# Softmax denominators inverted on GpSimd, and rows of maxima moved by transfers from strided query tiles

## What was changed

The transpose on TensorE and the copy on ScalarE are gone. A query tile now holds every fourth column of the 512 queries, so that partition p of the maxima has the queries 4p to 4p+3, and SP moves each f16 part straight from GpSimd's tile into a row of `queries` (128 pieces of 8 bytes). These transfers now stand ahead of those of the sums. The reciprocal on VectorE is replaced by an integer first guess and four Newton steps on GpSimd. The first calls of each engine's list drop the arguments that are gone, and their part of the diff is left out below. The slots of `st` are indexed by the key tile alone.

```diff
--- before.py
+++ after.py
@@ -33,13 +33,13 @@
 KCHUNK = 1024
 NKC = S // KCHUNK
 CHUNKS = QT * NKC
-ITEMS = KT + 1
-AUX_ITEM = KT // 2
 BATCH = 4
 NBATCH = KT // BATCH
 PV_AT = 1
 LATE = 2
 PBUFS = 16
+INV_MAGIC = float(0x7ef31200)
+INV_STEPS = 4
 STBUFS = 3
 VCOL = 2 * D
 GROUPS = P // VCOL
@@ -73,17 +73,7 @@
 
 def item_base(step):
 
-    return 1 + ITEMS * step
-
-
-def aux_item(step):
-
-    return 0 if isinstance(step, int) and step == -1 else item_base(step) + AUX_ITEM
-
-
-def exp_item(step, j):
-
-    return j if isinstance(step, int) and step == UNITS - 1 else j + (1 if j >= AUX_ITEM else 0)
+    return KT * step
 
 
 def build(nc, x, w_qk, w_vr, b_qk, b_vr, w_out, b_out, w1, b1, w2, b2,
@@ -160,11 +150,11 @@
         shift_back = sb("shift_back", [P, QT])
         shift_rest = sb("shift_rest", [P, QT])
         max_parts = sb("max_parts", [P, SHIFTS * QT], F16)
-        max_rows = sb("max_rows", [SHIFTS * QT, 2, P], F16)
         o_in = sb("o_in", [P, 2, GROUPS, QW])
         o_pairs = sb("o_pairs", [P, 2, 2, QW])
         o_sum = sb("o_sum", [P, 2, QW])
         inv_sum = sb("inv_sum", [P, QW])
+        inv_rest = sb("inv_rest", [P, QW])
         o_out = sb("o_out", [P, QW])
         wqk_sb = sb("wqk_sb", [P, KH, 2 * E])
         wvr_sb = sb("wvr_sb", [P, KH, E + N_EXPERTS])
@@ -382,14 +372,12 @@
                     if not first:
                         wait_alone(sp, st_full, item_base(s), sp_turns)
                         load_unit(s + 1, 1 - t, LOW, b_loaded[1 - t])
+                    wait_alone(sp, parts_ready, s + 2, sp_turns)
+                    for n in range(SHIFTS):
+                        sp.dma_start(queries[SHIFT_AT + n:SHIFT_AT + n + 1, 1 - t, :],
+                                     max_parts[:, n * QT:(n + 1) * QT]).then_inc(b_loaded[1 - t], 16)
                     if sums:
                         load_sums(s)
-
-                    wait_alone(sp, st_taken, aux_item(s) + 1, sp_turns)
-                    for n in range(SHIFTS):
-                        sp.dma_start(queries[SHIFT_AT + n:SHIFT_AT + n + 1, 1 - t, :].rearrange("a (q c) -> a q c", q=QT),
-                                     max_rows[n * QT:(n + 1) * QT, 1 - t, :]).then_inc(b_loaded[1 - t], 16)
-                    if sums:
                         store_rows(s)
 
             step(-1, 1, first=True, sums=False)
@@ -508,14 +496,13 @@
                 else:
                     wait_alone(pe, sem_, value, pe_turns)
 
-            def score_slot(n):
-
-                pe_wait(st_taken, n - STBUFS + 1)
+            def score_slot(n, j):
+
+                pe_wait(st_taken, n - (STBUFS - 1 if j >= KT % STBUFS else KT % STBUFS - 1))
 
             def exp_scores(s, t, j):
-                item = exp_item(s, j)
-                score_slot(item_base(s) + item)
-                nc.tensor.matmul(st[:, (1 + item) % STBUFS, :], keys[LOW:LOW_END, t, j * P:(j + 1) * P],
+                score_slot(item_base(s) + j, j)
+                nc.tensor.matmul(st[:, j % STBUFS, :], keys[LOW:LOW_END, t, j * P:(j + 1) * P],
                                  queries[LOW:LOW_END, t, :], start=True, stop=True).then_inc(st_full, 1)
 
             def max_scores(s, t, j):
@@ -524,24 +511,16 @@
                 if half == 0:
                     pe_wait(ring_free, CHUNKS * (s + 2) + c - 1)
                 qt, kc = c // NKC, c % NKC
-                ins = nc.tensor.matmul(ring[:, c % 2, half, :], queries[0:SPLIT_ROWS, t, qt * P:(qt + 1) * P],
+                ins = nc.tensor.matmul(ring[:, c % 2, half, :], queries[0:SPLIT_ROWS, t, qt:QB:QT],
                                        keys[0:SPLIT_ROWS, t, kc * KCHUNK + half * 512:kc * KCHUNK + (half + 1) * 512],
                                        start=True, stop=True)
                 if half:
                     ins.then_inc(ring_full, 1)
 
-            def turn_maxima(s):
-
-                slot = 0 if isinstance(s, int) and s == -1 else (1 + AUX_ITEM) % STBUFS
-                score_slot(aux_item(s))
-                pe_wait(parts_ready, s + 2)
-                nc.tensor.transpose(st[:, slot, 0:P // 2].bitcast(F16)[0:SHIFTS * QT, 0:P],
-                                    max_parts[:, :], identh[:, :]).then_inc(st_full, 1)
-
             def pv_batch(s, t, b, half):
 
                 if half == 0:
-                    pe_wait(st_taken, item_base(s) + exp_item(s, BATCH * (b + 1) - 1) + 1)
+                    pe_wait(st_taken, item_base(s) + BATCH * (b + 1))
                     if b == 0:
                         wait(pe, ranks_copied, 1)
                         pe_wait(pv_copied, s)
@@ -554,7 +533,7 @@
                 if half:
                     last.then_inc(pv_done, 1)
 
-            def step(i, t, maxima=True, exp=True, prev=True, turn=True):
+            def step(i, t, maxima=True, exp=True, prev=True):
 
                 s = 2 * i + t
                 if maxima:
@@ -562,8 +541,6 @@
                 if exp:
                     pe_wait(b_loaded[t], B_LOADS * (i + 1))
                 for j in range(KT):
-                    if j == AUX_ITEM and turn:
-                        turn_maxima(s)
                     if exp:
                         exp_scores(s, t, j)
                     if maxima:
...
@@ -695,35 +672,22 @@
                 wait(act, sums_loaded, O_LOADS * (s - 1))
                 nc.scalar.activation(pv_sb[:, :], pv[:, :], ACT.Copy).then_inc(pv_copied, 1)
 
-            def copy_maxima(s, t):
-
-                wait(act, st_full, aux_item(s) + 1)
-                if not (isinstance(s, int) and s < 1):
-                    wait(act, b_loaded[1 - t], B_LOADS * ((s + 1) >> 1))
-                slot = 0 if isinstance(s, int) and s == -1 else (1 + AUX_ITEM) % STBUFS
-                nc.scalar.activation(max_rows[:, 1 - t, :], st[:, slot, 0:P // 2].bitcast(F16)[0:SHIFTS * QT, 0:P],
-                                     ACT.Copy).then_inc(st_taken, 1)
-
-            def step(i, t, prev=True, turn=True):
+            def step(i, t, prev=True):
                 s = 2 * i + t
                 for j in range(KT):
-                    if j == AUX_ITEM and turn:
-                        copy_maxima(s, t)
-                    item = exp_item(s, j)
-                    wait(act, st_full, item_base(s) + item + 1)
+                    wait(act, st_full, item_base(s) + j + 1)
                     wait(act, pv_done, NBATCH * s + j // BATCH + 1 - PBUFS // BATCH)
-                    nc.scalar.activation(probs[:, j % PBUFS, :], st[:, (1 + item) % STBUFS, :], ACT.Exp, scale=0.25).then_inc(st_taken, 1)
+                    nc.scalar.activation(probs[:, j % PBUFS, :], st[:, j % STBUFS, :], ACT.Exp, scale=0.25).then_inc(st_taken, 1)
                     if j == BATCH + PV_AT + 2 and prev:
                         copy_pv(s)
 
-            copy_maxima(-1, 1)
             step(0, 0, prev=False)
             step(0, 1)
             with act.Fori(1, 63) as i:
                 step(i, 0)
                 step(i, 1)
             step(63, 0)
-            step(63, 1, turn=False)
+            step(63, 1)
             copy_pv(128)
 
             def expert_step(i, t):
@@ -838,25 +802,18 @@
                                         ring[:, c % 2, :, :].rearrange("p a b -> p (a b)"),
                                         axis=X_AXIS, op=ALU.max).then_inc(ring_free, 1)
 
-            def invert(s):
-
-                wait(dve, o_summed, s)
-                nc.vector.reciprocal(inv_sum[:, :], o_sum[:, 1, :]).then_inc(inv_ready, 1)
-
             def negate(u, t):
 
                 wait(dve, ring_free, CHUNKS * (u + 1))
                 nc.vector.tensor_reduce(neg_max[:, t, :], chunk_max[:, t, :, :], axis=X_AXIS, op=ALU.max, negate=True).then_inc(neg_ready, 1)
 
-            def step(i, t, sums=True, between={}):
+            def step(i, t, between={}):
 
                 u = 2 * i + t + 2
                 wait(dve, neg_ready, u - 1)
                 for c in range(CHUNKS):
                     if c in between:
                         between[c]()
-                    if c == CHUNKS - 2 and sums:
-                        invert(u - 2)
                     max_chunk(u, t, c)
                     if c == 0 and not (isinstance(u, int) and u == 0):
                         negate(u - 1, 1 - t)
...
@@ -969,6 +924,7 @@
 
                 u = 2 * i + t + 1
                 wait_alone(pool, neg_ready, u + 1, pool_turns)
+                wait_alone(pool, b_loaded[t], B_LOADS * (i + 1), pool_turns)
                 nm = neg_max[:, 1 - t, :]
                 p = [max_parts[:, n * QT:(n + 1) * QT] for n in range(SHIFTS)]
                 nc.gpsimd.tensor_scalar(p[0], nm, 1 / SHIFT_SCALE[0], 1.0, ALU.mult, ALU.mult).then_inc(pool_own, 1)
@@ -986,6 +942,20 @@
                 if sums:
                     scale(u - 1)
 
+            def invert(s):
+
+                done = (1 + 3 * INV_STEPS) * (s - 1) + 1
+                total = o_sum[:, 1, :]
```

(24 more changed lines are left out.)

## The program it belongs to

```python
xn = layernorm(x)                                    # (1, 4096, 256)
q, k, v = split(xn @ Wqkv + bqkv)                    # 16 heads of 16
attn = softmax(einsum('bqhd,bkhd->bhqk', q, k) / 4)  # 4096 x 4096 per head
a = einsum('bhqk,bkhd->bqhd', attn, v) @ Wout + bout
e = argmax(xn @ wr + br)                             # one of 8 experts per token
f = gelu(xn @ w1[e] + b1[e]) @ w2[e] + b2[e]
return x + a + f
```

## Baseline

| what | value |
|---|---|
| TensorE, VectorE, ScalarE, GpSimd busy in the span | 2884.2, 2541.8, 2404.2, 582.0 us |
| the same between 1000 and 2000 us | 970.1, 977.9, 922.2, 194.6 us |
| reciprocal on VectorE (line 844), 128x64 | 128 times, 546 ns each |
| transpose of the maxima (line 538) | 219 ns each |
| ScalarE's copy of them (line 704) | 128 times, 262 ns each |
| GpSimd's second addition of sums (line 994), 128x128 | 454 ns each |
| GpSimd's copy of values (line 966), 128x512 | 610 ns each |

### Its profile

How to read it: one execution, slowest core, us unless ns; L and a number is a source line. 1 busy time by engine, 2 the same in 40 slices (tenths; PEclk the granted TensorE clock), 3 DMA queues, 4 the chain that set the end, 5 groups by cost and what they waited for, 6 DMA issues and landing times.

```text
span 3031.0 us, 99113 instructions
## 1 busy us (share of the span) xinstructions
PE 2884.2 (95%) x26738; PEld 1159.7 (38%) x26738; DVE 2541.8 (84%) x2663; ACT 2404.2 (79%) x4626; POOL 582.0 (19%) x1530
## 2 busy tenths in 40 slices
PE   6989999999999999999999999999999999889998
PEld 4413333333333333333333333333333333278887
DVE  5699999999999999999999999999999999321111
ACT  5269999999999999999999999999999999712221
POOL 0012222222222222222111111111111111112231
PEclk9879999999999999999999999999999999999999
DMA  5313333333333333333322222222222223355553
GB/s 188 88 36 62 62 62 60 59 62 61 59 63 62 63 63 63 63 63 62 63 62 62 62 62 61 62 61 58 62 62 59 61 62 62 80 210 205 199 218 122
DMA packets 258493, 246.61 MB, mean 81 GB/s; under 512 B 196882, under 2 KB 234008, under 8 KB 240280
## 3 DMA queue, kind: packets, MB, share of 16 engines
q1 hardware_dynamic: 251546, 229.89, 33.5%
q0 software_dynamic: 6912, 16.28, 1.4%
HBM read 186.77 MB, written 27.04 MB: 71 GB/s over the span
## 4 chain that ended last, share of the span: by engine, by line
PE 84%; issue 5%; ACT 4%; DVE 3%; POOL 1%; SPq 1%; DMA 1%; POOLq 0%; ACTq 0%; DVEq 0%
PE pv L552 35%; PE st L518 31%; PE ring L625 5%; PE st L636 5%; PE ring L527 3%; ACT big L715 3%; DVE chunk_max L837 2%; PE ring L487 2%; ACT pv_sb L696 1%; POOL v_unit L966 1%; PE st L460 1%; SPq L363 0%; PE st L614 0%; DVE stats L776 0%; PE ring L470 0%
## 5 line engine op out<-in xcount | busy, mean ns | idle before, releaser
L837 DVE TENSOR_REDUCE chunk_max<-ring 128x1 f32<-128x1024 f32 x2048 | 2355.4, 1215 | 54.4 <-PE ring L527 42.6
L715 ACT ACTIVATE big<-st 128x512 f32<-128x512 f32 x4096 | 2196.9, 595 | 207.1 <-PE st L518 150.8
L552 PE MATMUL pv<-big,v_unit 128*32 128x256 f32 x16384 | 1310.8, 392 | 61.4 <-POOL v_unit L966 33.7
L518 PE MATMUL st<-queries,keys 51*128 51x512 f16 x4096 | 1289.3, 381 | 9.6 <-issue 6.5
L527 PE MATMUL ring<-keys,queries 48*128 48x512 f16 x4096 | 1265.5, 385 | 13.9 <-DVE chunk_max L837 11.8
L518 PEld LDWEIGHTS st<-queries,keys 51*128 51x128 f16 x4096 | 344.0, 93 | 946.9 <-issue 858.1
L552 PEld LDWEIGHTS pv<-big,v_unit 128*32 128x32 f32 x16384 | 326.6, 108 | 679.6 <-issue 666.7
L527 PEld LDWEIGHTS ring<-keys,queries 48*128 48x128 f16 x4096 | 356.0, 93 | 89.3 <-DVE chunk_max L837 42.4
L992 POOL TENSOR_TENSOR o_pairs<-o_in 128x256 f32<-128x256 f32 x128 | 93.3, 729 | 1041.6 <-DMA o_in<-pv_sb 1041.6
L736 ACT ACTIVATE big<-ring,b_sb 128x256 f32<-128x256 f32 x184 | 77.0, 470 | 241.3 <-PE ring L625 241.3
L625 PE MATMUL ring<-big,v_all 128*128 128x256 f32 x736 | 164.4, 382 | 0.8 <-DVE big L926 0.8
(11 more groups left out here) (99 smaller groups left out, 869.6 us busy)
## 6 DMA issues: line engine op xcount, KB each, us to landing
keys<-k_parts SPq DMA_DIRECT2D x256, 256.0 KB
v_all<-w SPq DMA_DIRECT2D x46, 1024.0 KB, 6.8
keys<-k_parts SPq DMA_DIRECT2D x256, 128.0 KB
o_in<-pv_sb SPq DMA_DIRECT2D x1024, 32.0 KB, 2.2
queries<-q_parts SPq DMA_DIRECT2D x256, 32.0 KB
queries<-max_rows SPq DMA_DIRECT2D x384, 1.0 KB
x_sb<-x SPq DMA_DIRECT2D x4, 1024.0 KB, 9.6
token_rows<-wide SPq DMA_DIRECT2D x4, 1024.0 KB, 4.6
```

Source lines behind the costliest of these rows:

```text
L518: nc.tensor.matmul(st[:, (1 + item) % STBUFS, :], keys[LOW:LOW_END, t, j * P:(j + 1) * P], queries[LOW:LOW_END, t, :], start=True, stop=Tr ...
L552: last = nc.tensor.matmul(pv[c:c + VCOL, lo:hi], v_unit[:, t, j, :], probs[:, j % PBUFS, lo:hi], start=(j < 4 and half == 0), stop=(j >= K ...
L715: nc.scalar.activation(probs[:, j % PBUFS, :], st[:, (1 + item) % STBUFS, :], ACT.Exp, scale=0.25).then_inc(st_taken, 1)
L837: nc.vector.tensor_reduce(chunk_max[:, t, c // NKC, c % NKC:c % NKC + 1], ring[:, c % 2, :, :].rearrange("p a b -> p (a b)"), axis=X_AXIS, ...
```

## A guess before measuring

The prediction took a loop through the sync engine's in-order queue as the bound: 13.1 + 1.7 + 1.5 + 6.6 + 1.8 = 24.7 us per unit, 5.5 over 19.2 in about 126 units, some 690 us more: 3720 us, range 3530 to 3830.

## On the chip

Run time went up by 22.6%.

The changed kernel takes 3718.41 us (median of 4 runs, 3715.26 to 3721.11), against 3033.05 us before, measured beside it: 1.2258 times the time, interval 1.2239 to 1.2278. The profiled execution has a span of 3716.7 us, and TensorE's granted clock is 0.883 of full speed, where it was 0.983.

A forecast was written before the change was run, and what follows sets the result against it.

The forecast's parts named there:

- this loop: Sync engine's in-order queue: loads, rows of maxima, sums, GpSimd's scaling and store run in series, 24.7 us per unit.
- 13.1 us of issues: Sync engine, from a unit's first load: 5.4 for the loads, 2.1 for the rows, 5.6 for the sums.
- 1.7 of landing: After the sync engine's issues: the last sums land 1.7 us later.
- 1.5 for two additions: GpSimd, once the sums have landed: two additions with two waits, 0.73 + 0.45 + 0.36 = 1.5 us.
- 6.6 for inverse and product: GpSimd: 13 dependent operations and 13 waits of 0.19 us, 6.3 us; with the final product 6.6 us.
- 1.8 to the next load: After the final product: 0.61 us to the store's issue, 0.66 for the issue, 0.52 to the next load.
- The 5.5 us more for each of 126 units: Whole kernel: 5.5 us over 19.2 per unit, in about 126 units, adds some 690 us.
- hidden behind the wait for the sums: Sync engine before the change: issuing three rows of maxima, 1.96 us, fell within the wait for the sums.
- several us to spare: Sync engine before the change: the store waited for the scaled output with several us of slack.
- a fall of TensorE's granted clock: TensorE: idle stretches could lower its clock, but its work has about 6 us of slack per unit.
- a unit bound by VectorE: VectorE without its 0.55 us reciprocal: a unit would fall to about 18.7 us if nothing else bound.
- The other side that the forecast named: Issue times mostly back-pressure, GpSimd operations overlap; loop fits in VectorE's 18.7 us, time about 2972 us; faster 0.08.

## Looking back

### Why the prediction was right

The forecast was 3720 us within 3530 to 3830; the kernel takes 3718.4.

**The main cause.** The sync engine issues in order, and its queue holds a ring: a unit's store waits for output that GpSimd scales from the sums of the same unit, and the next unit's loads stand behind that store. The forecast said that the change closes this loop. It was closed before, with some 16.9 us of work (estimated from the 2.3 us of slack below) under the 19.2 us that VectorE's work set; the change lengthens it. With the division made by 13 dependent GpSimd operations, and the rows of maxima issued ahead of the sums, the ring takes 24.6 us a unit. With the store moved behind the next unit's loads and nothing else changed, the kernel takes 3179.7 us in place of 3718.4. The 147 us that it is still slower than the kernel before go with a smaller ring, of 19.5 to 20.8 us: rows, sums, GpSimd's scaling and its next parts. With the reciprocal back on VectorE and all else of the change kept, the kernel takes 3013.8 us.

**Its terms.** The forecast summed, for a unit, 13.1 us of issues, 1.7 of landing, 1.5 for two additions, 6.6 for inverse and product, and 1.8 to the next load: 24.7 us. The trace has 12.7, 1.7, 1.7, 6.5 and 1.8: 24.5 us, and 24.6 on average over 1000 us. The issues were put 0.4 us too high: the forecast read those of the eight sum transfers from a unit of the kernel before where they took 5.47 us, and in the units around it they took 5.15, as they do in the changed kernel (5.21). The additions with their waits were put 0.2 us too low, since the wait between the second addition and the first guess is 0.36 us and was counted as 0.18. The scalar operations on 128x64, estimated at 0.25 us from 0.19 at 4 elements, take 0.24, and the other waits 0.18 to 0.20. The 5.5 us more for each of 126 units came out as 5.4. The sum was this close partly because errors offset each other; the stated range of 300 us is what the argument could promise.

**Hidden and not hidden.** The forecast said that the rows' issue had been hidden behind the wait for the sums, and would count once it went ahead of them. With the Newton steps in the kernel before, where the rows still go behind, the kernel takes 3470.3 us, 248 less than the changed kernel, which is 2.0 us a unit; the rows' issue with its gap is 2.1 us in the trace. With the reciprocal on VectorE and the rows in the new way the loss is nothing, since the ring then just fits under VectorE's time.

**The slack.** The forecast gave the store "several us to spare" in the kernel before. That step was loose: the store waited 4.3 us on average, but only 2.3 us of a unit were slack, namely GpSimd's wait of 3.04 us for VectorE's reciprocal less the 0.77 us that this handover takes when VectorE inverts at once. The 2.3 us account for the runs. The Newton chain lasts 6.56 us in place of 0.77, 5.8 us more; less 2.3 and times 126 units that is 440 us, and the kernel before with the Newton steps alone lost 439.5. The rows ahead of the sums take 2.1 us, just under 2.3: with the reciprocal on VectorE nothing was lost, and GpSimd's wait for it shrank to 0.91 us, near its 0.77. Both together are 5.6 us a unit beyond the slack, where 5.4 were measured. The forecast's sum did not use the slack, as it added up the whole ring.

**The clock.** The forecast allowed for a fall of TensorE's granted clock and gave it no price, because TensorE would have about 6 us of slack in each unit. The clock did fall, from 0.983 to 0.883 on average, to half clock for 3 to 9 us after waits of 3.05 and 5.6 us. TensorE's busy time rose with it from 18.6 to 20.2 us a unit, so of the 6 us 4.4 were left, and TensorE still idled that long. The fall is a consequence of the ring and did not set the unit. Two Newton steps fewer take 362.8 us off, 126 times the 2.88 us that they last, which leaves no room for a share of the clock in what sets the unit.

**What was gained and given back.** The forecast put a unit bound by VectorE at about 18.7 us without the reciprocal. No run here shows that: with the reciprocal off VectorE, one ring or another was always longer (24.6, 22.9, 21.7 or 19.5 us). The new way of the rows, without the transpose and the copy, did bring something: 17 us with the reciprocal back on VectorE (ratio 0.9943). The other side that the forecast named, issue times that are mostly back-pressure and GpSimd operations that overlap, didn't come: the eight transfers of sums take 5.2 us to issue with the DMA engines 26% busy, and took 5.15 in most units before, with 32%; and between dependent GpSimd operations there is a gap of 0.18 to 0.20 us and no overlap.

### What to carry to other kernels

In an in-order queue, a store that waits for work fed by a transfer of the same round turns every issue in the round, the landing and the other engine's whole chain into one ring; add them up before lengthening any of them. The slack is not the wait ahead of the store, which holds the ring's own landing and work (10.0 us in the changed kernel, with no slack at all); it is what the ring's members wait for something outside the ring, here 2.3 us for VectorE. Such a store can be issued one round later, behind the next loads, by moving one call, which took 539 of 3718 us off here. And an engine that was 19% busy before the change can still set the pace, if the operations moved onto it depend on one another and others wait for the last.

### What the runs showed of the hardware beyond the forecast

- A dependent chain of small GpSimd operations costs much in waits beside its work: a Newton step takes 1.44 us (the first begins at 1516.80, the second at 1518.24), of which 0.88 us are its three operations and 0.56 the gaps between them.
- A stationary f16 tile that takes every fourth column loads in 109 to 111 ns, against 92 ns contiguous. With the reciprocal back on VectorE the matmul behind it took 390 ns, against 381 in the same stretch of the kernel before, and the kernel was no slower than before.
- Three transfers of 128 pieces of 8 bytes take the sync engine 1.84 us to issue, and three of 4 rows of 256 bytes took 1.96: the shape of these small transfers hardly matters to the issuer.
- TensorE's waits in the changed kernel are 4.0 us on average (157.1 us in 39), and the clock answered to them differently: after a wait of 1.04 us (to 1559.04) it stayed at 1.00; after 3.05 us (to 1509.77) it fell once work had begun again and was at half for some 3 us; after 5.6 us (to 1535.69) it was at half from the start and for some 9 us of full work. The levels are those of the Trainium skill, "TensorE: Matmul & The Clock Gate", "Part 1: The HAM clock gate": 1.2 GHz cold and 2.4 GHz warm; the trace agrees, with a granted clock of 0.52 in 1512 to 1514 us and 1.00 from 1514 us on.
